# Four GNN layers on one core: the edge lists read from HBM once for both graphs, and in layer 3 the head products issued ahead of an addition

**Trace summary.** How to read it: one execution, slowest core, us unless ns; L and a number is a source line. 1 busy time by engine, 2 the same in 40 slices (tenths; PEclk the granted TensorE clock), 3 DMA queues, 4 the chain that set the end, 5 groups by cost and what they waited for, 6 DMA issues and landing times. The chain is left out here.

```text
span 4641.3 us, 74032 instructions
## 1 busy us (share of the span) xinstructions
PE 3255.6 (70%) x14810; PEld 2314.8 (50%) x14898; DVE 3260.6 (70%) x11038; ACT 2262.4 (49%) x8991; POOL 2854.2 (61%) x2739
## 2 busy tenths in 40 slices
PE   1577875987826777745777774677773668888886
PEld 0366664665624555524555553444542346666664
DVE  5887775866646666674777765678876368887886
ACT  0355554665623334344666664343333445665565
POOL 0277776777757777724777760777771076666632
PEclk9955555567656666667667677666666779888889
DMA  1000000000024444424555551444442286666641
GB/s 53 1 2 2 2 2 12 14 8 13 12 57 128 128 130 133 129 33 127 141 140 147 140 112 58 124 132 127 128 126 26 96 238 195 199 198 191 195 114 64
DMA packets 237673, 449.61 MB, mean 97 GB/s; under 512 B 82056, under 2 KB 134182, under 8 KB 236902
## 3 DMA queue, kind: packets, MB, share of 16 engines
q0 software_dynamic: 130816, 317.16, 26.4%
q1 hardware_dynamic: 106544, 128.90, 8.7%
HBM read 416.04 MB, written 29.80 MB: 96 GB/s over the span
## 5 line engine op out<-in xcount | busy, mean ns | idle before, releaser
L1554 POOL DMA_INDIRECT rows.4<-feats,by_dst_other.1 x464 | 509.4, 1098 | 459.9 <-issue 443.7
L1554 POOL DMA_INDIRECT rows.2<-feats,by_dst_other.1 x464 | 491.8, 1060 | 270.7 <-issue 135.4
L1554 POOL DMA_INDIRECT rows.3<-feats,by_src_other.1 x448 | 480.4, 1072 | 257.3 <-issue 132.6
L1554 POOL DMA_INDIRECT rows.1<-feats,by_dst_other.1 x464 | 490.7, 1058 | 177.8 <-issue 133.5
L963 POOL DMA_INDIRECT by_dst_records<-r_rec.1,r_idx.1 x448 | 443.2, 989 | 161.1 <-issue 127.8
L963 POOL DMA_INDIRECT by_src_records<-r_rec.2,r_idx.2 x416 | 412.5, 991 | 143.8 <-issue 104.7
L1774 ACT ACTIVATE rows.4<-rows.4,xres.1 128x65 f32<-128x65 f32 x1856 | 448.0, 335 | 0.9
L1685 PE MATMUL m_p.4<-rows.4,xres.1 128*128 128x264 f32 x1044 | 337.1, 454 | 101.8 <-DVE rows.4 L1923 67.4
L1666 PE MATMUL m_p.3<-rows.3,m_oh.3 128*128 128x260 f32 x896 | 390.9, 586 | 23.9 <-DVE rows.3 L1923 23.1
L1774 ACT ACTIVATE rows.2<-rows.2,e_prob.2 128x33 f32<-128x33 f32 x1856 | 397.9, 315 | 0.0
L1685 PE MATMUL m_p.1<-rows.1,m_oh.1 128*128 128x260 f32 x522 | 262.6, 607 | 31.4 <-issue 17.6
(11 more groups left out here) (750 smaller groups left out, 8584.5 us busy)
## 6 DMA issues: line engine op xcount, KB each, us to landing
e_line.1<-by_dst_own_row SPq DMA_DIRECT2D x29, 512.0 KB, 4.1
e_line.2<-by_dst_own_row SPq DMA_DIRECT2D x29, 512.0 KB, 4.5
e_line.4<-by_dst_own_row SPq DMA_DIRECT2D x58, 256.0 KB, 5.0
e_line.3<-by_src_own_row SPq DMA_DIRECT2D x28, 512.0 KB, 3.9
xres.1<-by_dst_masks SPq DMA_DIRECT2D x232, 48.0 KB
e_mask.2<-by_dst_masks SPq DMA_DIRECT2D x29, 320.0 KB
rows.1<-feats,by_dst_other.1 POOLq DMA_INDIRECT x464
rows.2<-feats,by_dst_other.1 POOLq DMA_INDIRECT x464
```

The lines of the kernel that those rows point to most:

```text
L1554: pool.indirect_dma_start(out=rows[:, s % RING, :], out_offset=None, in_=feats, in_offset=bass.IndirectOffsetOnAxis(ap=g.other[:, s:s + 1] ...
```

**Starting point.**

| what | value |
|---|---|
| time before, median of 3 runs | 4658.92 us (4655.89 to 4863.28) |
| the profiled execution's own time | 4643.1 us |
| its span, first to last instruction | 4641.3 us |
| mean granted clock of TensorE | 0.698 of full |
| busy: TensorE, VectorE, GpSimd, ScalarE | 70%, 70%, 61%, 49% |
| start of the first histogram | 71.3 us |
| edge stream of layer 3 | some 3750 to 4536 us |

**Computes.**

```python
h = (x @ W).reshape(n_nodes, heads, out_ch)
e = leaky_relu(alpha_s[src] + alpha_d[dst], 0.2)
ex = exp(e - segment_max(e, dst)[dst])
a = ex / (segment_sum(ex, dst)[dst] + 1e-16)
out = segment_sum(h[src] * a[:, :, None], dst)
```

**Modification.** There are two edits, in different places.

**Loads.** `by_dst` needs `dst` as key and `src` as other end, and `by_src` the reverse. Now one tile `k_to` takes `dst` and one tile `k_from` takes `src`, each once, and both graphs read them in their two parts. That leaves three lists to load in place of five. Each list is cut into three transfers in place of two: 112 rows (EVEN), the 15 rows up to 127, and the single row. Each list has a semaphore of its own, and the memsets of VectorE, the loads, the self loops and the chain of 28 instructions on VectorE stand in one block, where before a block's end lay between them: VectorE waits for `dst` ahead of the key's part of the chain for `by_dst`, for `src` ahead of its records, and for the weight ahead of the last copy. `key_parts` and `record` hold the same instructions as before, with the memsets of the tails of `k_lo` and `k_hi` ahead of the records and linked once in place of twice.

**Layer 3.** With two convolutions, and for groups 1 and 2 of each chunk, the products of the next group are issued ahead of the addition of the pair behind.

```diff
-            g.k_key = sb("k_key", [P, COLS], I32, c)
...
-            g.k_other = sb("k_other", [P, COLS], I32, c)
...
+        first, second = graphs
+        to = sb("k_to", [P, first.cols], I32, c)
+        came = sb("k_from", [P, first.cols], I32, c)
+        first.k_key, first.k_other, second.k_key, second.k_other = to, came, came[:, 0:second.cols], to[:, 0:second.cols]
+        ld = [sig(f"sort_loaded{j}") for j in range(3)]
...
-                sp.wait_ge(init.sem, init.at(G))
-                for g, key_in, other_in, w_in in sorts:
-                    loads = [(g.k_key[:, 0:EC], key_in), (g.k_other[:, 0:EC], other_in)]
-                    if w_in is not None:
-                        loads.append((g.k_w[:, 0:EC], w_in))
-                    for dst, src in loads:
-                        sp.dma_start(dst[0:FULL, :], src[0:FULL * EC].rearrange("(p c) -> p c", c=EC)).then_inc(ld.sem, 16)
-                        sp.dma_start(dst[FULL:FULL + 1, 0:REST], src[FULL * EC:E].rearrange("(p c) -> p c", p=1)).then_inc(ld.sem, 16)
-                sp.wait_ge(init.sem, init.at(3 * G))
...
-                sp.wait_ge(ld.sem, ld.at(16 * n_loads))
...
-        with nc.Block() as block:
...
+                dve.memset(to[:, :], PAD_KEY).then_inc(init.sem, 1)
+                dve.memset(came[:, :], PAD_KEY).then_inc(init.sem, 1)
+                dve.memset(second.k_w[:, :], 0.0).then_inc(init.sem, 1)
...
+                dve.wait_ge(loops.sem, loops.at(2))
+                dve.wait_ge(ld[0].sem, ld[0].at(48))
+                key_parts(first)
+                dve.wait_ge(ld[1].sem, ld[1].at(48))
+                record(first)
+                key_parts(second)
+                record(second)
...
+            @block.sync
+            def _(sp):
+                EVEN = FULL // 16 * 16
+                for j, (dst, given) in enumerate(((to, sorts[0][1]), (came, sorts[0][2]), (second.k_w, sorts[1][3]))):
+                    sp.wait_ge(init.sem, init.at(j + 1))
+                    sp.dma_start(dst[0:EVEN, 0:EC], given[0:EVEN * EC].rearrange("(p c) -> p c", c=EC)).then_inc(ld[j].sem, 16)
+                    sp.dma_start(dst[EVEN:FULL, 0:EC], given[EVEN * EC:FULL * EC].rearrange("(p c) -> p c", c=EC)).then_inc(ld[j].sem, 16)
+                    sp.dma_start(dst[FULL:FULL + 1, 0:REST], given[FULL * EC:E].rearrange("(p c) -> p c", p=1)).then_inc(ld[j].sem, 16)
+                sp.wait_ge(init.sem, init.at(7))
...
-                        if i > 0:
+                        if NC == 2 and 0 < i and not last:
+                            scale(gg + 1)
                             add_group(c, 2 * i - 1, tiles[0])
-                        scale(gg + 1)
+                        else:
+                            if i > 0:
+                                add_group(c, 2 * i - 1, tiles[0])
+                            scale(gg + 1)
```

More of the change, by code:

```diff
@@ L246, in sort_edges @@
             g.k_table = sb("k_table", [P, 2, B + 1, T], F32, c)
-        ld, lds, prep = sig("sort_loaded"), sig("sort_stored"), sig("sort_prepared")
-        init = sig("sort_init")
+        lds, prep = sig("sort_stored"), sig("sort_prepared")
+        init, loops = sig("sort_init"), sig("sort_loops")
+        first, second = graphs
+        assert first.loop_cols and not second.loop_cols and first.cols >= second.cols
+        to = sb("k_to", [P, first.cols], I32, c)
+        came = sb("k_from", [P, first.cols], I32, c)
@@ L251, in sort_edges @@
+        first.k_key, first.k_other, second.k_key, second.k_other = to, came, came[:, 0:second.cols], to[:, 0:second.cols]
+        ld = [sig(f"sort_loaded{j}") for j in range(3)]
         blanks = [sb("k_blank", [g.rows, 4 * P, 4], F32, c) for g in graphs]
         with ExitStack() as c2, nc.Block() as block:
-            n_loads = sum(4 + (2 if s[3] is not None else 0) for s in sorts)
-            @block.vector
-            def _(dve):
-                for g in graphs:
-                    dve.memset(g.k_key[:, :], PAD_KEY)
-                    if g.k_w is not None:
-                        dve.memset(g.k_w[:, :], 0.0)
-                    dve.memset(g.k_other[:, :], 0).then_inc(init.sem, 1)
-                for blank in blanks:
-                    dve.memset(blank[:, :, :], 0.0).then_inc(init.sem, 1)
-                dve.wait_ge(init.sem, init.at(2 * G))
-                for blank in blanks:
-                    dve.memset(blank[:, :, 1:2], -1.0).then_inc(init.sem, 1)
@@ L304, in link, with key_parts @@
                     dve.wait_ge(prep.sem, prep.at(n[0]))
-                for g in graphs:
+                def key_parts(g):
                     COLS = g.cols
-                    link(dve.tensor_copy(g.k_f[:, :], g.k_key[:, :]))
+                    link(dve.tensor_copy(g.k_f[:, :], g.k_key[:, 0:COLS]))
                     if g.loop_cols:
@@ L326, in _ @@
                         link(dve.memset(g.k_rec[:, :, 3], 0.0))
-                    link(dve.memset(g.k_lo[:, COLS:COLS + 2 * B], 0.0))
-                    link(dve.memset(g.k_hi[:, COLS:COLS + 2 * B], 0.0))
-                prep.base += n[0]
+                dve.memset(to[:, :], PAD_KEY).then_inc(init.sem, 1)
+                dve.memset(came[:, :], PAD_KEY).then_inc(init.sem, 1)
+                dve.memset(second.k_w[:, :], 0.0).then_inc(init.sem, 1)
+                for blank in blanks:
+                    dve.memset(blank[:, :, :], 0.0).then_inc(init.sem, 1)
@@ new lines, in _ @@
+                dve.wait_ge(init.sem, init.at(5))
+                for blank in blanks:
+                    dve.memset(blank[:, :, 1:2], -1.0).then_inc(init.sem, 1)
+                dve.wait_ge(loops.sem, loops.at(2))
[5 more added lines that the diff above has]
+                record(second)
+                prep.base += n[0]
+            @block.sync
@@ new lines, in _ @@
+            def _(sp):
[6 more added lines that the diff above has]
+                sp.wait_ge(init.sem, init.at(7))
+                for g, blank in zip(graphs, blanks):
+                    sp.dma_start(g.records.rearrange("(c q) f -> c q f", q=4 * P), blank[:, :, :]).then_inc(lds.sem, 16)
@@ L333, in sort_edges, with _ @@
+            @block.gpsimd
+            def _(pool):
+                pool.wait_ge(init.sem, init.at(2))
+                pool.iota(to[:, EC:EC + T], [[P, T]], base=0, channel_multiplier=1).then_inc(loops.sem, 1)
+                pool.iota(came[:, EC:EC + T], [[P, T]], base=0, channel_multiplier=1).then_inc(loops.sem, 1)
+        init.base += 7
+        loops.base += 2
+        for j in range(3):
+            ld[j].base += 48
+        lds.base += 16 * G
         hist = {g: Histogram(nc, sig, sb, ps, c, g, C, B, T) for g in graphs}
-        first, second = graphs
@@ L335, in sort_edges @@
-        assert first.cols >= second.cols
         with nc.Block() as block:
@@ L985, in read_sorted @@
     W = 4 * P
[L986 removed]
+    prep, ld, tr = sig("sort_prepared"), sig("lines_loaded"), sig("sort_turned")
     lin, mad, lst = sig("lines_made"), sig("masks_made"), sig("lines_stored")
```

30 lines of the change are left out of this document (10 added, 20 removed).

**Effect.** Run time went down by 0.95%.

The changed kernel takes 4606.41 us (median; 4604.01 to 4612.27), beside 4657.41 us for the kernel before on the same chip. The medians lie 51 us apart. The ratio is 0.9905, with a 95% interval of 0.9894 to 0.9917, which is 44 us less (39 to 49), and by 2% the same. The profiled execution took 4604.84 us, with a span of 4603.0. One execution of each kernel (7531.43 and 4863.28 us) was disturbed; range and ratio leave it out, the medians are of all six.

The account below looks back on a forecast made before the run. No single engine bounds the whole; each stage is priced by its last wait. Loads gain 43.1 us and layer 3 gains 6, so 4658.9 - 49.1 = 4609.8, say 4610 us; range 4581 to 4636 us.

Parts of the forecast that it names:

- the 6 of layer 3: Layer 3's chunk loop: moving products into VectorE's wait gains 0.2 us in each of 28 steps, 6 us.
- The loads: Start of the kernel: the chain on the keys starts at 15.2 us in place of 58.27, gaining 43.1 us.
- The split: Loads: 112 rows should take all 16 engines, so a list takes 0.6 us in place of 8.73.
- the prediction had 29: Loads: rival that each list still rides on one engine; gain 29 us, total time 4624 us; chance 0.06.
- The advice against two transfers to disjoint partitions: Loads: by it the split gives nothing; the prediction held it does not apply, as 127 rows use one engine of sixteen.
- The time did not come back: Stages after the loads: rival that a later stage waits longer, half of 43.1 us lost, 4631 us; chance 0.12.
- The slower rival: Layer 3, groups 1 and 2: delayed additions hold a buffer and TensorE stands, up to 72 us, 4688 us; chance 0.04.
- 0.2 is what the loop can gain: Layer 3: TensorE's 0.2 us wait per chunk for exponentials is all the loop gains before TensorE's own work limits.
- The closing of the next pair: Layer 3, group 2: TensorE's closing at 4102.07 lets the next addition come at most 0.45 us earlier, not 1.25.
- the wait of VectorE: Layer 3: VectorE's wait for closed pairs should fall from 94.7 us by about 26 x 1.25.
- The wait for the exponentials: Layer 3: TensorE's wait for ScalarE's exponentials should fall from 5.2 us towards 0.
- TensorE's own work: Layer 3: the rest of TensorE's time before turning back the exponentials, taken as the loop's limit after a 0.2 us gain.

Follow-up runs that it names:

- the loads alone: The changed kernel with layer 3's old order, so only the load edit is new: 4606.85 us, ratio 0.9907 to the kernel before.
- whole lists: The changed kernel with each of its three lists loaded as 127 rows and one, not 112, 15 and 1: 4618.71 us (one execution).
- the swap: The kernel before with only the layer 3 edit, products ahead of the addition, and its old loads: 4652.93 us, ratio 1.0003.
- Five edits that shorten a wait in layer 3: Changed kernel with group 1's products earlier (with or without the layer 3 edit, or with TensorE's turn later), VectorE's shift earlier, or both: 4605.73 to 4620.06 us.
- the one with five split lists: The kernel before, with its five lists and two blocks, each list loaded as 112, 15 and 1 rows: 4615.74 us (one execution).
- the kernel with the extra work at the head: The changed kernel with two unread VectorE memsets added ahead of the scores in every layer 3 chunk: 4621.55 us.
- the filled kernel: The kernel with group 1's products first, plus 38 zero-adding TensorE matmuls per layer 3 chunk around group 1's picks: 4585.08 us, ratio 0.9845 to the kernel before.
- the products first: The changed kernel with VectorE making each layer 3 chunk's group 1 products right after the scores: 4605.73 us.

**Why the prediction was right in its total, and wrong in layer 3.**

- **The total.** 4610 us was forecast, 4606.4 measured; the difference to before was forecast as 49.1 us and is 51.0 here, 44.8 for the loads alone beside their own runs of before. That the total came so near is luck in part. Of the 49.1, 43.1 were there and the 6 of layer 3 were not; what stands in their place is that the kernel before took 4657.4 us beside this result and 4651.7 beside the loads alone.
- **The loads** went step by step as worked out. The chain was to start at 15.2 us and started at 15.56, bounded by the `dst` load as said; the chain took 12.82 us in place of 13.05; the gain was 42.9 for 43.1. The split did what its rows said (112 rows over all the engines), and whole lists gave 30.5 us in their experiment, where the prediction had 29. The blank store beside the chain cost nothing.
- **The advice against two transfers to disjoint partitions** (the Trainium skill, "DMA: Bandwidth & Descriptors", section "Rules for kernel authors") does not reach this case. It is given there for two halves that both spread over all 16 engines. The whole list of 127 rows doesn't spread (share 0.07), so there was something to win. Splitting each of five lists, and nothing else, brought 39.3 us.
- **The time did not come back** before layer 3: the sort kept its 43 us, and the loads alone gave the whole gain. The slower rival did not occur; TensorE's wait for an addition was 0.6 us in 720.
- **Layer 3.** The failed term is "0.2 is what the loop can gain", 28 steps of it, 6 us. Measured: nothing (a ratio of 1.0003; 1.2 to 1.5 us of stretch). The size is small, but the reasoning was wrong in more than size. The closing of the next pair did cap the swap, as said. But the wait of VectorE was to fall by 26 x 1.25 = 32 us, and the swap took 5.4. The wait for the exponentials was to go to 0 and was 11.7 us, 11.4 without the swap. I took "TensorE's own work" for a fixed length. It is not: it depends on the granted clock, and of the 3.13 us that VectorE waited some 1.5 were TensorE at half speed in the pair that opens at 4096.65 with 2.10 us and is joined in 1.59, in place of 1.13 and 1.05. That row was in front of me, beside openings of 1.16.
- **The gain elsewhere that this hid.** Five edits that shorten a wait in layer 3 gave between 0.7 us gained and 14 lost. The one that keeps the clock up behind the picks gave 20.6.

What stays open: why a chunk takes the same 27.3 us at a clock of 0.88 as at 0.94, in the kernel before and in the one with five split lists even within one trace, though the chunks with a second fall take 1.7 us more in the kernel with the extra work at the head; and why in the filled kernel the clock stays up for four chunks, falls in six, stays up for six and falls in nine. The chunks of nearly all kernels settle at 27.3 us whatever is moved, as if the loop kept step with the clock's changes; no run here shows that apart from the rest. The filling was tried only together with the products first, and only at one place of the chunk.

**What to carry to other kernels.**

Look at the count of a transfer's rows. Here 127 rows went at 24 GB/s with a DMA share of 0.07, and the same list cut into 112, 15 and 1 ran at a share of 1.07; cut off the largest multiple of 16, and read the DMA share in a window to see it. Before a wait is priced, look at the granted clock of the instructions that it waits for: two lengths of the same matmul in one loop (1.05 and 1.97 us) say that a part of the wait is made by the clock, and here moving instructions gained nothing. If moving a wait changes the place of the waits and not the period, look for the one thing that is not in the order.

**What the runs showed of the hardware.**

- In the changed kernel TensorE's granted clock falls to 0.5 once in each 27.3 us chunk of layer 3, behind a stretch in which the engine was busy 2.77 of 4.40 us, with picks of 0.18 us and holes of 0.65. In the kernel before it falls in most chunks a second time, behind a wait of 2.31 us. Thirty-eight matmuls that add zero per chunk end the falls behind the picks, keep the clock at 1.00 through 11 of 28 chunks, and make the kernel 20.6 us faster. The Trainium skill tells of this kind of loop in "TensorE: Matmul & The Clock Gate", section "HAM oscillation — how this bites in real kernels", for waits on a DMA that slow each turn again; these runs agree, and show it for thin work as well.
- The holes marked issue, 0.59 to 0.65 us each, stand where the program has TensorE's queue load a word ahead of picks (four tile numbers) or ahead of the opening of a pair. The Trainium skill gives about 600 ns as the floor of such a load ("DMA: Bandwidth & Descriptors", section "Latency and other measured facts"); the trace agrees in size, and no run took a load away to show it.
- Products made 1.5 us earlier in the chunk (17.7 in place of 19.2 us behind the carries), or VectorE's shift 2.3 us earlier (6.0 in place of 8.3), changed the median by less than 5 us.
